# A two-layer mixture-of-experts kernel: expert registers read a block ahead, scatters paced by TensorE, eight shared-expert blocks moved

## What was changed

It does three things. TensorE reads the expert's register for block g + 2 in iteration g, behind the second gate/up product of block g + 1, into one of two registers; before, it read it directly before use. POOL's scatters of layer 0 wait for TensorE's progress: half 0's for the shared expert's tiles (three a tile) and then the key/value products (two a product), half 1's for one gate/up product of the block loop each. And of layer 1's half 1 only 8 shared-expert blocks stand before its 23 routed blocks, the other 8 behind them; the combines of layer 1 are put at other blocks to match.

```diff
-for _h in range(2):
-    BLOCKS += [Block(1, _h, _b, False) for _b in range(2 * HT)] + [Block(1, _h, _b, True) for _b in range(NB1)]
+BLOCKS += [Block(1, 0, _b, False) for _b in range(2 * HT)] + [Block(1, 0, _b, True) for _b in range(NB1)]
+
+BLOCKS += [Block(1, 1, _b, False) for _b in range(HT)] + [Block(1, 1, _b, True) for _b in range(NB1)]
+BLOCKS += [Block(1, 1, _b, False) for _b in range(HT, 2 * HT)]
...
-    COMBINE_AT.setdefault(LAYER0_BLOCKS + SHARED1 + NB1 + 4 + _n, []).append(2 * SCATTERS + _n)
-    COMBINE_AT.setdefault(ALL_BLOCKS + _n // 2, []).append(2 * SCATTERS + SCATTERS1 + _n)
+    COMBINE_AT.setdefault(PREP_AT[1] + TABLE_AT + 8 + _n * 2 // 3, []).append(2 * SCATTERS + _n)
+    COMBINE_AT.setdefault(ALL_BLOCKS - HT + 3 + _n * 2 // 5, []).append(2 * SCATTERS + SCATTERS1 + _n)
...
+                for i in range(SCATTERS):
+                    t, k = HT * h + i // TOPK0, i % TOPK0
+                    n = TOPK0 * t + k
+                    s = n % SCATTER_DEPTH
+                    if n >= SCATTER_DEPTH:
+                        pool.wait_ge(scat_in[s], 16 * (n // SCATTER_DEPTH))
+                    if h == 1:
+                        pool.wait_ge(gu_mm, 1 + i)
+                    elif i < SCATTERS // 2:
+                        pool.wait_ge(sh_dn_mm, 5 + i // 3)
+                    else:
+                        pool.wait_ge(kv_mm, 1 + (i - SCATTERS // 2) // 2)
+                    pool.indirect_dma_start(xg[h], bass.IndirectOffsetOnAxis(ap=slot_idx[:, t, k:k + 1], axis=0),
+                                            tok[:, t, :], None).then_inc(scat_in[s], 16)
...
+            def block_expert(k):
+
+                if k.layer == 0:
+                    expert[k.g % 2] = pe.value_load(table[0:1, k.half, k.b:k.b + 1], min_val=0, max_val=E0 - 1)
+                elif k.routed:
+                    if k.b == 0:
+                        pe.wait_ge(table1_done, k.half + 1)
+                    expert[k.g % 2] = pe.value_load(table1[0:1, k.half, k.b:k.b + 1], min_val=0, max_val=E1 - 1)
...
                 if nxt:
                     block_up(nxt, 1)
+                if g + 2 < ALL_BLOCKS:
+                    block_expert(BLOCKS[g + 2])
                 if g + 2 < ALL_BLOCKS and BLOCKS[g + 2].routed:
                     block_turn(BLOCKS[g + 2])
```

More of the change, by code:

```diff
@@ L116 @@
 GATHERS = 2 * SCATTERS + 2 * SCATTERS1
+PREP_AT = (NB + 8 + SCATTERS, LAYER0_BLOCKS + 3 + (SCATTERS - 1) * 2 // 5 + 1)
 COMBINE_AT = {}
@@ L121 @@
 for _n in range(SCATTERS1):
-    COMBINE_AT.setdefault(LAYER0_BLOCKS + SHARED1 + NB1 + 4 + _n, []).append(2 * SCATTERS + _n)
-    COMBINE_AT.setdefault(ALL_BLOCKS + _n // 2, []).append(2 * SCATTERS + SCATTERS1 + _n)
-PREP_AT = (NB + 8 + SCATTERS, LAYER0_BLOCKS + 3 + (SCATTERS - 1) * 2 // 5 + 1)
+    COMBINE_AT.setdefault(PREP_AT[1] + TABLE_AT + 8 + _n * 2 // 3, []).append(2 * SCATTERS + _n)
+    COMBINE_AT.setdefault(ALL_BLOCKS - HT + 3 + _n * 2 // 5, []).append(2 * SCATTERS + SCATTERS1 + _n)
 RECUR_AT = PREP_AT[1] + LOGITS_AT + 2
@@ L553, in _, with rows_out @@
                     .then_inc(bo_added, 1)
-            for h in range(2):
+            def rows_out(h):
                 pool.wait_ge(slots_done, h + 1)
@@ L589, in rows_out1 @@
                                                 tok[:, t, :], None).then_inc(scat1_in[h], 16)
+            rows_out(0)
+            rows_out(1)
             outputs_in(0, 0)
@@ L795, in block_turn @@
                 mm.then_inc(x_tp, 1)
-            expert = [None]
+            expert = [None, None]
+            def block_expert(k):
[5 more added lines that the diff above has]
+                    expert[k.g % 2] = pe.value_load(table1[0:1, k.half, k.b:k.b + 1], min_val=0, max_val=E1 - 1)
             def block_up(k, c):
@@ L806, in block_up @@
                     if c == 0:
-                        expert[0] = pe.value_load(table[0:1, k.half, k.b:k.b + 1], min_val=0, max_val=E0 - 1)
                         for part, (first, _) in enumerate(W_CHUNKS):
@@ L811, in block_up @@
                     rows_ = xt[:, k.n % 2, c, :]
-                    weights = wgu[:, bass.ds(expert[0], 1), c, :].rearrange("p a n -> p (a n)")
+                    weights = wgu[:, bass.ds(expert[k.g % 2], 1), c, :].rearrange("p a n -> p (a n)")
                 elif k.routed:
[L814 to L818, removed]
+                    if c == 0 and k.b == 0:
+                        pe.wait_ge(wgu1_in, 32)
                     rows_ = xt[:, k.n % 2, c, :]
-                    weights = wgu_1[:, bass.ds(expert[0], 1), c, :].rearrange("p a n -> p (a n)")
+                    weights = wgu_1[:, bass.ds(expert[k.g % 2], 1), c, :].rearrange("p a n -> p (a n)")
                 else:
@@ L1014, in _ @@
             block_turn(BLOCKS[1])
+            block_expert(BLOCKS[0])
+            block_expert(BLOCKS[1])
             block_up(BLOCKS[0], 0)
```

## What the kernel has to compute

```python
x = L0_attn_x                                   # (4, 512, 256)
xn = _layernorm(x)
x = x + linear_attention(xn) + ffn0(xn)         # 32 experts, 8 chosen for each token, SI = 2 * 176
xn = _layernorm(x)
return x + gated_recurrence(xn) + ffn1(xn)      # 8 experts, 2 chosen for each token

# each ffn:
h = silu(x @ wg.T) * (x @ wu.T)                 # every chosen expert, width 176
acc = acc + cw[:, None] * (h @ wd.T)            # cw: the routing weight
shared = silu(x @ sWg.T) * (x @ sWu.T) @ sWd.T  # width 352, for every token
```

## The kernel as it stood

| | before |
|---|---|
| median of 3 runs | 1402.87 us (1400.69 to 1403.41) |
| profiled execution, time | 1391.76 us |
| its span in the trace | 1389.7 us |
| mean granted TensorE clock | 0.897 |
| PE busy | 1050.2 us (76%) |
| DVE, ACT, POOL busy | 472.2, 332.3, 330.0 us |
| chain that ended last | PE 64%, issue 12%, another core or an unknown queue 9%, DVE 6% |
| PE idle before the gate/up product (L827, `wgu`) | 90.2 us, of which issue 89.9 |
| DMA moved | 201.85 MB, of which indirect DMAs 41.96 MB |

### Its profile

How to read it: one execution, slowest core, us unless ns; L and a number is a source line. 1 busy time by engine, 2 the same in 40 slices (tenths; PEclk the granted TensorE clock), 3 DMA queues, 4 the chain that set the end, 5 groups by cost and what they waited for, 6 DMA issues and landing times.

```text
span 1389.7 us, 17400 instructions
## 1 busy us (share of the span) xinstructions
PE 1050.2 (76%) x4400; PEld 689.9 (50%) x4400; DVE 472.2 (34%) x1379; ACT 332.3 (24%) x921; POOL 330.0 (24%) x346
## 2 busy tenths in 40 slices
PE   5937132887777888888888888887777898299993
PEld 4724010544444555555555555564444564188762
DVE  6513001663211222222233333323255534354234
ACT  3201000112222323223323233332101241024420
POOL 3276774000000000000122332103256600620004
PEclk9978566898899999999999999989889899599996
DMA  9997221001655444444556666644324530312324
GB/s 352 378 374 286 102 103 67 0 0 34 238 186 155 140 136 139 141 141 139 159 174 182 180 182 180 200 136 155 114 88 129 172 99 8 107 42 73 93 92 132
DMA packets 120034, 201.85 MB, mean 145 GB/s; under 512 B 16527, under 2 KB 81039, under 8 KB 119047
## 3 DMA queue, kind: packets, MB, share of 16 engines
q1 hardware_dynamic: 104583, 158.78, 34.7%
q0 software_dynamic: 15360, 41.96, 9.6%
HBM read 115.75 MB, written 84.93 MB: 144 GB/s over the span
## 4 chain that ended last, share of the span: by engine, by line
PE 64%; issue 12%; another core or an unknown queue 9%; DVE 6%; DMA 4%; POOL 2%; ACT 1%; SPq 1%; POOLq 0%; DVEq 0%; ACTq 0%
PE banks L827 25%; PE banks L851 16%; PE banks L837 4%; PE banks L794 4%; DMA xb<-xg 3%; PE banks L731 1%; PE banks L784 1%; PE banks L690 1%; PE banks L665 1%; POOL xg L588 1%; PE banks L673 1%; PE banks L920 1%; POOL yk L579 1%; PE banks L632 1%
## 5 line engine op out<-in xcount | busy, mean ns | idle before, releaser
L827 PE MATMUL banks<-wgu,xt 128*128 x944 | 391.5, 498 | 90.2 <-issue 89.9
L579 POOL DMA_INDIRECT yk<-yg,slot_idx x160 | 154.7, 967 | 804.4 <-issue 469.0
L851 PE MATMUL banks<-wd,ht 88*128 88x256 f32 x944 | 251.0, 389 | 16.6 <-issue 9.8
L1495 DVE COPY ht<-banks 88x256 f32<-88x256 f32 x268 | 112.6, 420 | 435.5 <-PE banks L837 321.8
L827 PEld LDWEIGHTS banks<-wgu,xt 128*128 128x128 f32 x944 | 148.7, 196 | 176.4 <-issue 174.7
L1131 ACT ACTIVATE sg<-banks 128x176 f32<-128x176 f32 x268 | 85.1, 318 | 509.6 <-PE banks L827 433.2
L851 PEld LDWEIGHTS banks<-wd,ht 88*128 88x128 f32 x944 | 164.8, 194 | 37.5 <-issue 14.5
L565 POOL DMA_INDIRECT xg<-tok,slot_idx x128 | 124.1, 969 | 79.7 <-issue 36.7
L1501 DVE TENSOR_TENSOR hid<-sg,banks 128x176 f32<-128x176 f32 x268 | 90.5, 338 | 146.3 <-ACT sg L1131 141.1
L1137 ACT COPY yb<-banks 128x256 f32<-128x256 f32 x236 | 87.8, 372 | 146.7 <-PE banks L851 136.0
L837 PEld LDWEIGHTS banks<-cst,hid 128*88 128x88 f32 x536 | 68.3, 127 | 81.2 <-issue 53.8
(11 more groups left out here) (228 smaller groups left out, 844.8 us busy)
## 6 DMA issues: line engine op xcount, KB each, us to landing
wd<-in_wdn SPq DMA_DIRECT2D x236, 176.0 KB
xb<-xg SPq DMA_DIRECT2D x236, 128.0 KB
yg<-yb SPq DMA_DIRECT2D x236, 128.0 KB
xg<-zeros SPq DMA_DIRECT2D x46, 640.0 KB
wgu<-in_wgu SPq DMA_DIRECT2D x1, 4576.0 KB, 17.7
wgu<-in_wgu SPq DMA_DIRECT2D x2, 2112.0 KB, 11.3
wgu<-in_wgu SPq DMA_DIRECT2D x2, 1408.0 KB, 8.1
xg<-tok,slot_idx POOLq DMA_INDIRECT x160
```

What stands on the lines that cost most here:

```text
L579: pool.indirect_dma_start(yk[:, n % YK_RING, :], None, y, bass.IndirectOffsetOnAxis(ap=idx[:, t, k:k + 1], axis=0))\
L827: mm = pe.matmul(bank[2 + k.g % 2][:, 0:2 * F0], rows_, weights, start=c == 0, stop=c == 1, skip_group_check=True)
L851: mm = pe.matmul(bank[7][:, 0:D], ht[:, k.g % 2, c, :], weights, start=start and c == 0, stop=c == 1 and (k.routed or k.part == 1), skip_g ...
L1495: v.tensor_copy(ht[:, k.g % 2].rearrange("p c n -> p (c n)"), bank[6][0:FH, 0:D]).then_inc(ht_done, 1)
```

## A guess before measuring

It took TensorE to set layer 0's pace, scatters to hold up the start, and POOL's scatters layer 1: 1403 - 115 - 40 - 30 = 1218 us, raised to 1232 us, range 1185 to 1330.

## Timing with the edit

Faster: a run takes 18.1% less time than it did.

The kernel after takes 1150.7 us (median of 9 runs, 1143.04 to 1156.51), the kernel before, timed beside it, 1402.94 us (10 runs, 1399.58 to 1410.34). The ratio is 0.8187, with a 95% interval of 0.8161 to 0.8214: 252 us less. The forecast was 1232 us, so the change brought 81 us more than that. The profiled execution of the kernel before was somewhat shorter than its timed ones (1391.76 us), so between the two traces the difference is 243 us. The profiled execution of the kernel after took 1149.04 us, its span is 1146.9 us, the mean granted TensorE clock 0.930.

What follows compares the result with a forecast made beforehand.

Steps and rivals of the forecast that it cites:

- The pacing: Before layer 0, 140 to 237 us: pacing half 0's scatters and moving half 1's frees some 60 us, net 40 us.
- The register read: Layer 0's block loop: reading a block ahead removes 0.43 and 0.26 us a block; 0.6 us over perhaps 190 blocks, 115 us.
- slower case: Read stays exposed and 64 scatters beside layer 0 cost about 1 us each: about 1435 us; chance of slower 0.07.
- The 20 us taken back: Attention stage: about 20 us of the start's gain comes back, since some scatters now run where 0 ran.
- The forecast's base: Stretch before layer 0 from 140 to 237 us, with TensorE busy for only 22.5 of 97 us.
- my mechanism: Before layer 0: the unknown queue in the chain was taken for instructions arriving behind scatter packets.
- The fear that the read would stay exposed: Layer 0's blocks: reads before the token transposes stay hidden only if the sequencer has enough matmuls queued.
- Layer 1 and the tail: Layer 1 and the end: later combines, earlier waits for rows and a shorter tail, net 30 us.
- The tail: After the last routed store, 29.7 us: with shared blocks over the gathers about 15 us of it stays.
- The 25 us from combines moved off POOL's 16 scatters: Layer 1: the chain runs through 16 scatters, some 20 us, then a gather; later combines save about 25 us.
- 10 us of earlier waits for rows: Layer 1: half 1's routed blocks come 8 blocks earlier and wait for their rows, perhaps 10 us lost.
- 14 put on for doubt: Whole kernel: likeliest time put at 1232 us, above the sum of 1218, since the first term can fail in part.

## Afterwards

### Why the prediction was wrong

The direction was right, and the size was not: forecast 1232 us with 1185 to 1330 as the range, measured 1150.7 us. The gain, 252 us between the medians and 243 us between the traces, has two main parts. The pacing of layer 0's scatters brought block 0, the first of the block loop, from 347 to 228 us, 119 us; alone, it brought block 0 to 225 us. The register read a block ahead took layer 0's 190 blocks from 648 to 551 us, 97 us; alone, it took them to 550 us, and another 7 us off layer 1. The new block order brought the rest, about 15 us at the end.

**The pacing: the step that failed.** The prediction took the idle time before layer 0 for instructions that come late behind the packets of the scatters, hoped for 60 us, and took 20 back for the attention stage, where scatters now run: net 40. Three times as much came, 119 us. The mechanism was another. With the scatters cut to a sixteenth of their bytes, DMA engines 3% busy, the stall stood (block 0 at 360 us, 1392 us in all); with the full scatters not tied to TensorE but 2.66 us apart instead of 1.27, it was gone (block 0 at 271 us, 1301 us); with half 1's 64 scatters issued without pacing beside the same blocks, it came back there (1193 us, 43 more than the kernel after, where they cost nothing). What held the start up is that POOL issued indirect DMAs without a pause, and that TensorE's completion signals came 10 to 30 us late meanwhile; why they are late stays open. The forecast, in its slower case, divided idle time by scatters, about 1 us for each, and so had a scatter that is moved cost again at its new place. But the cost isn't one of the scatter; it comes with the long unbroken run of them. Paced, the 32 scatters tied to the key/value products and the 64 beside the blocks cost next to nothing: blocks 40 to 64, each with a scatter, took 2.56 us each (61.4 us for 24), and 2.54 us with the read alone, without scatters there. The 20 us taken back never came.

The forecast's base was too small as well. It looked from 140 us on, where TensorE was idle for 74.5 of 97 us. But from 57 to 140 us, beside the earlier scatters, TensorE already stood for 34 of 83 us, and for 10 in the kernel after; the shared expert's last product was loaded at 177.5 us before and at 108.3 after. And what I had read spoke against my mechanism: from 138 to 190 us, the worst stretch, the trace of before has no instruction packet at all.

**The register read: right, and a little too large.** I forecast 115 us from 0.6 us a block. The gap of 0.43 us went whole, and the first gate/up pair fell by 0.21 us, not 0.26: 0.64 us a block, 3.18 to 2.54. Times 190 that would be 122 us; 97 came, and 7 more in layer 1. Why not all came is argued, not tested: faster blocks meet transfers that are not faster (the chain shows waits of 4.8, 8.9 and 7.8 us for token rows in layer 0's second half, the last two right behind the issue of layer 1's expert weights at 675.1 and 699.0 us, where before there was one of 8.6 us, behind the same at 909.5 us), and two stretches are set in part by other things in both kernels: the first 20 blocks, where the experts' weights are still loading (75.4 us before, 65.6 after), and the last ones, beside a burst of 16 scatters. The fear that the read would stay exposed at its new place didn't come true: no issue gap is left in a block.

**Layer 1 and the tail: right in sum, not in its parts.** I forecast 30 us net from the new order; the traces show 27 (0.7, 11.9 and 14.3), but some 7 of them are the register read's. The tail gave 14 us of the 15 that I forecast. The 25 us from combines moved off POOL's 16 scatters, less 10 us of earlier waits for rows, came to about 4 instead of 15: with the old order put back, the stretch from block 189 to block 267 took 353.1 us for 348.8, and the whole 15.6 us more, nearly all of it in the tail. All in all I forecast 40, 115 and 30 us, less 14 put on for doubt; the traces show 119 for the pacing, about 104 for the read and about 20 for the order.

The bursts themselves stayed: the timeline of the kernel after, where POOL issues layer 1's 16 scatters for half 0 from 742.8 to 762.8 us (start us, us, engine, what, idle before and its end):

```profile
754.88 0.63 PE L853 MATMUL banks<-cst,hid 128*88 128x128 f32 x2
...
761.84 0.96 POOL L597 DMA_INDIRECT xg<-tok,slot_idx  x1 [0.30 <-issue]
...
765.74 0.42 DVE L1515 COPY ht<-banks 88x256 f32<-88x256 f32 x1 [13.55 <-remote]
...
766.22 2.08 PE L867 MATMUL banks<-wd,ht 88*128 88x256 f32 x4 [9.10 <-DVE ht L1515]
```

VectorE copies at 765.74 what TensorE had ready at 755.51, once POOL's burst is over, and TensorE stands for 9.10 us. The same stall that the change cured in layer 0 is still in layer 1, in both kernels; that pacing would cure it there too was not tried.

### What to carry to other kernels

When handovers from TensorE take about 10 us and no transfer or engine is busy enough to explain it, look at what POOL does: a long run of indirect DMAs issued without a pause is reason enough. Pauses cure it, at no cost while the scatters are not themselves the limit. They needn't stand between any two: in the kernel after POOL issued 25 scatters from 61.6 to 100.3 us, in groups of two to six with pauses of 1.1 to 2.2 us, and TensorE was busy for 40.63 of the 43 us from 57 to 100. How long a run may be was not measured; one of eight, from 180.83 to 190.66 us, held VectorE and ScalarE up by some 1.4 us at most, while with half 1's scatters unpaced the stall set in at the fifth or sixth in a row. Tie the scatters to a count of the engine that must not stall. A register read right before its use costs its latency in every turn of a loop; read a turn ahead into a second register, and check in the chain that no issue gap is left.

### What the runs showed of the hardware

- While POOL issued indirect DMAs 1.27 us apart, with 0.30 us between two, VectorE started up to 31 us after the product that it waited for (183.1 to 214.35 us); TensorE followed VectorE within 0.1 us in the same stretch (203.81 to 203.87 us). With pauses of about 1.7 us the delays were gone, and with groups of two to six and pauses of 1.1 to 2.2 us TensorE stood for 2.4 of 43 us. It doesn't depend on bytes: at 64 bytes a row the delay reached 24.5 us (207.25 to 231.79 us). Through which path the signals are held was not shown.
- The Trainium skill's page "SBUF — State Buffer", section "Who interferes with whom", names the port pair that VectorE and GpSimd share as the one place where engines contend, and says that TensorE and ScalarE never wait on anyone. The traces here don't bear on ports, but they show that GpSimd's issue can hold up ScalarE by way of the signals that it waits for: in the kernel with half 1's scatters in one go ScalarE waited 20.4 us in two waits for TensorE's gate/up products.
- The granted clock was lower where TensorE stood idle: 0.60 from 140 to 190 us before, 0.93 after. The products that ran in the start were slower as well: a key/value matmul took 742 ns in the mean before and 649 ns after.
- The kernel before varied from 1354 to 1410 us over the runs on record, the kernel after from 1143 to 1157 us.
